# Unread matmuls added on TensorE at four places of a two-layer decoder

### What does this kernel compute?

```python
x = x + _L0_attn_ref(_layernorm(x), ...)            # 16 heads of 8
x = x + _L0_xattn_ref(_layernorm(x), ctx, ctx, mask, ...)
x = x + _L0_ffn_ref(_layernorm(x), ...)             # 8 experts, 2 for each row, 256 hidden
x = x + _L1_attn_ref(_layernorm(x), ...)            # 16 heads of 64, rotary, causal: "wide attention"
x = x + _L1_xattn_ref(_layernorm(x), ctx, ...)      # context scores, then context mix
x = x + _L1_ffn_ref(_layernorm(x), ...)             # 8 experts, 1 for each row, 512 hidden, gelu
return x

# two-expert network, expert e, at most 256 rows:
y = (xin @ W[e]) * silu(xin @ V[e]) @ W_out[e]
# last network:
h = gelu(x @ w1[e] + b1[e]); y = h @ w2[e] + b2[e]
```

### What does the change do?

A helper issues matmuls of the 128 x 128 identity with 512 columns of a weight that lies in SBUF, into a PSUM bank whose contents nobody reads. It is called at four places: eight matmuls ahead of the two-expert network's first transpose; ten at that network's end, once its last transposed tile and the first loaded group of result tiles are there; eight after wide attention's last tile; and eight ahead of the last network's first transpose.

```diff
+def keep_busy(pe, k, bank, count):
+
+    for _ in range(count):
+        pe.matmul(bank, k.ident[:], k.l1_wv[:, 0], start=True, stop=True)
...
 def two_expert_ffn(nc, k):
...
+            keep_busy(pe, k, ps_h[1][:, 0].rearrange("p f c -> p (f c)"), 8)
             for i in range(NE + 2):
                 if i < NE:
                     transposes(i)
...
                 if i >= 2:
                     output(i - 2)
+            pe.wait_ge(xt_ready, NE)
+            pe.wait_ge(k.choice_loaded[0], 32)
+            keep_busy(pe, k, ps_t[:], 10)
...
 def wide_head_attention(nc, k):
...
             pipeline(pe, NT, step, LAST, 2, 8)
+            pe.wait_ge(crossed[1], NT)
+            keep_busy(pe, k, ps_qk[:, 0], 8)
...
 def one_expert_ffn(nc, k, out_rows):
...
+            keep_busy(pe, k, ps_h[1][:].rearrange("p f c -> p (f c)"), 8)
             pipeline(pe, NS, step, 4)
```

### Where does the old version spend its time?

One profiled execution on the slowest core, in us unless ns is written; L12 is line 12 of the kernel. 1 busy time (PEld: TensorE's weight loads), 2 busy tenths in 40 slices (PEclk: granted clock), 3 DMA queues, 4 the chain that ended last, 5 costly groups with the idle time before them and its releaser, 6 DMA issues. The chain is left out here.

```text
span 1987.5 us, 71172 instructions
## 1 busy us (share of the span) xinstructions
PE 1693.1 (85%) x28815; PEld 1399.2 (70%) x28815; DVE 1482.8 (75%) x3075; ACT 959.5 (48%) x2013; POOL 1389.1 (70%) x1184
## 2 busy tenths in 40 slices
PE   4999997899999837499999999999999689367676
PEld 3777776677777735388788888888888569356665
DVE  6888887688887682588889888888888566855564
ACT  3677775577776332345555434434344351234443
POOL 3777775677776345498988888888888339666665
PEclk9999999799998866799999999999999789678998
DMA  8500000000000041300000000000000147422211
GB/s 225 222 2 0 0 0 1 20 18 15 16 15 6 1 127 34 95 24 23 21 21 0 0 0 0 0 0 0 0 0 0 28 145 234 146 75 62 61 57 45
DMA packets 97199, 86.52 MB, mean 44 GB/s; under 512 B 12174, under 2 KB 83920, under 8 KB 96320
## 3 DMA queue, kind: packets, MB, share of 16 engines
q1 hardware_dynamic: 82688, 63.73, 10.4%
q0 software_dynamic: 6704, 15.61, 2.7%
q10 hardware_dynamic: 7696, 5.71, 1.1%
HBM read 58.77 MB, written 26.71 MB: 43 GB/s over the span
## 5 line engine op out<-in xcount | busy, mean ns | idle before, releaser
L1334 POOL TENSOR_TENSOR wa_rot<-wa_rot,wa_cross 128x1024 f32<-128x1024 f32 x128 | 308.4, 2409 | 55.2 <-DVE wa_cross L1546 55.2
L1543 DVE TENSOR_TENSOR wa_rot<-wa_ps_qk,cos 128x1024 f32<-128x1024 f32 x128 | 155.7, 1216 | 48.4 <-PE wa_ps_qk L1400 48.4
L1499 ACT COPY wa_pt<-wa_ps_svt 128x1024 f32<-128x1024 f32 x64 | 64.9, 1015 | 246.6 <-PE wa_ps_svt L1436 246.6
L391 POOL TENSOR_TENSOR sa_sd<-sa_sd,sa_mx 128x1024 f32<-128x1024 f32 x64 | 121.7, 1901 | 81.5 <-DVE sa_mx L606 81.5
L391 POOL TENSOR_TENSOR ca_sd<-ca_sd,ca_mx 128x1024 f32<-128x1024 f32 x64 | 121.7, 1901 | 69.4 <-DVE ca_mx L606 69.4
L1340 POOL TENSOR_TENSOR wa_sd<-wa_sd,wa_mx 128x1024 f32<-128x1024 f32 x64 | 121.8, 1902 | 49.5 <-DVE wa_mx L1559 49.5
L1400 PE MATMUL wa_ps_qk<-wa_xt,l_wq 128*128 128x128 f32 x1024 | 132.4, 283 | 4.7 <-DVE wa_cross L1546 0.7
L2210 DVE TENSOR_REDUCE m_wt<-l_ffn 128x1156 f32 x71 | 96.3, 1357 | 53.1 <-DVE m_y L2220 21.5
L1400 PE MATMUL wa_ps_qk<-wa_xt,l_wk 128*128 128x128 f32 x1024 | 133.4, 284 | 2.9 <-DVE wa_cross L1546 2.9
L2195 ACT ACTIVATE m_hid<-m_h,m_wt 128x128 f32<-128x128 f32 x284 | 81.0, 368 | 106.8 <-PE m_h L2167 71.6
L2167 PE MATMUL m_h<-m_xt,m_wt 128*128 128x128 f32 x568 | 87.9, 303 | 51.7 <-issue 42.9
(11 more groups left out here) (337 smaller groups left out, 4814.4 us busy)
## 6 DMA issues: line engine op xcount, KB each, us to landing
choice_dram<-sa_zero_rows SPq DMA_DIRECT2D x16, 512.0 KB, 14.9
choice<-choice_dram SPq DMA_DIRECT2D x32, 256.0 KB, 3.3
x_res<-in_x_dram SPq DMA_DIRECT2D x16, 256.0 KB, 6.7
ca_ctx_t<-in_ctx_t_dram SPq DMA_DIRECT2D x64, 64.0 KB, 1.8
c_index<-in_index_dram SPq DMA_DIRECT2D x2, 2048.0 KB, 7.9
xn_dram<-c_xn SPq DMA_DIRECT2D x16, 256.0 KB, 3.6
cs_ctx_t<-in_ctx_t_dram SPq DMA_DIRECT2D x16, 256.0 KB, 2.9
ctx<-in_ctx_dram SPq DMA_DIRECT2D x16, 256.0 KB, 4.9
```

The source lines that it names most:

```text
L391: pool.tensor_tensor(sd[:, v % 4], sd[:, v % 4], mx[:, v % 4].unsqueeze(2).to_broadcast([P, H0, SEQ]), ALU.subtract).then_inc(sub_ready, 1)
L1334: pool.tensor_tensor(rot[n][:, v % 2], rot[n][:, v % 2], cross[n][:], ALU.add)\
L1543: dve.tensor_tensor(rot[n][:, v % 2].rearrange("p f j t -> p (f j) t"), src.rearrange("p f j t -> p (f j) t"), bc(k.cos[:], 1, 2 * QUADS), ...
```

### What were the times without the change?

| what | value |
|---|---|
| median of three executions | 1993.99 us (1993.80 to 1995.07) |
| the profiled execution | 1989.31 us, its span 1987.5 us |
| mean granted clock of TensorE | 0.93 |
| busy share: TensorE matmul, VectorE, ScalarE, GpSimd | 85%, 75%, 48%, 70% |
| two-expert network | about 755 to 814 us |
| wide attention | about 814 to 1574 us |
| last network | about 1749 to 1980 us |
| granted clock, 750 to 755, 805 to 810, 810 to 815 us | 0.50, 0.50, 0.50 |
| granted clock, 1560 to 1570, 1570 to 1580, 1580 to 1590 us | 0.97, 0.54, 0.50 |
| granted clock, 1740 to 1750, 1750 to 1760, 1760 to 1770 us | 0.58, 0.57, 1.00 |

### What did the forecast say?

TensorE was taken to idle at four places, with the next work starting at half clock; delays against full-clock gains of -0.5, +1.5, -1.5 and +2 us summed to +1.5 us: 1995.5 us, range 1988 to 2001 us.

### Did it help?

The kernel needs nearly the same time, 0.37% more.

With the unread matmuls the kernel took 2002.62 us (median of 10, 1994.96 to 2004.15) against 1993.89 us before (median of 10, 1990.63 to 1995.93): ratio 1.0037, 95% interval 1.0024 to 1.005, which is 7.4 us (0.0037 x 1994) with 4.8 to 10.0 us as its interval. The change made the kernel slower. The profiled execution took 1999.06 us with a span of 1997.2 us, 9.7 us more than before.

What follows compares the result with a forecast made beforehand.

Steps and rivals of the forecast that it cites:

- what the full clock would give back: After the unread matmuls: 3 us in wide attention's query and key projections, some 2.5 us in the context scores.
- Prices: 512-column matmul: about 1.8 us at half clock, 0.9 us at full; clock rises some 4 us after steady work begins.
- Begin of the two-expert network: Eight matmuls there: hidden values start later but at full clock, first output ready at about the old time; -0.5 us.
- End of the two-expert network: Ten matmuls there: block ends 4.5 us later, the query and key projections give back 3 us; +1.5 us.
- End of wide attention: Eight matmuls after it: 1 us lost at the block's end, some 2.5 us won in context scores; -1.5 us.
- Last network: Eight matmuls ahead of its first transpose, for which gather 4 waits; half-clock work returns part; +2 us.
- The way to slower that was named: Clock falls again at once, only delays of 4.5 + 1 + 3 us stay: 2002 us; slower by over 0.2%: 0.30.

Runs made afterwards that it cites:

- the repeated change: The whole change run again with no edit, beside the kernel holding TensorE with copies; against the kernel before: 2005.06 us, ratio 1.0035 (1.0020 to 1.0049).

### Why the prediction missed

**What the prediction said.** The change would cost 1.5 us, no real difference: 1995.5 us, with 1988 to 2001 us as the range. Measured were 2002.62 us, 0.37% over before. The main cause is one that the prediction had itself, with too small a net: unread matmuls that outlast the idle time they fill. The step that failed is what the full clock would give back, 3 us in wide attention's first projections and 2.5 us in the context scores; in the trace of the change about 1 us and 0.4 us came back. Ten at the end of the two-expert network ran 5.4 us past VectorE's last scales and delayed wide attention by as much; eight ahead of the last network delayed its first scatter by 2.5 us. With the first of these alone the kernel was slower by a ratio of 1.0020 (1.0007 to 1.0032), with the second alone by 1.0018 (1.0004 to 1.0031), with the two other places alone by 1.0002 (0.9987 to 1.0017). The three sum to 1.0040, the whole change measured 1.0037; each has an interval of 0.0013 or more to either side, so the parts fit, and that they fit so well is luck. A kernel that held TensorE at the same two places with ScalarE copies, without an unread matmul, was slower by a ratio of 1.0036 (1.0023 to 1.0050).

**Prices, right.** A matmul of 512 columns was put at 1.8 us at half clock and 0.9 us at full, and the clock's rise at 4 us after steady work begins. The ten took 11.33 us (11 forecast), the eight from half clock 8.7 to 8.8 us (9 forecast); the rise came 3.3, 5.0 and 3.4 us after the first at the three places that began at half clock.

**Begin of the two-expert network, right.** Forecast was -0.5 us. The first scatter came 16.59 us after the stage's start, 16.52 us before: nothing. The mechanism was as forecast: the hidden values started 2.1 us later, but each of their groups of four matmul records took 1.03 us, where the first three had taken 1.91 to 1.92 us, which made it good. GpSimd's gathers didn't set this time; it stood idle for 3.22 us ahead of the first scatter (3.17 us before), waiting for the copied output.

**End of the two-expert network, the step that failed.** The prediction took a block end 4.5 us late and 3 us given back, since both the query and the key projection would run at full clock: +1.5 us. The stage grew by 5.3 us, and only about 1 us came back: from the start of wide attention the second tile's scores began after 29.89 us instead of 30.81 us. The query projection took 2.75 us instead of 3.38, but the key projection 3.78 us instead of 3.56: the clock was back at 0.50 from about 823.1 us, 4 us before the key projection began. With the ten matmuls alone the profile had the full clock for longer, and 2.4 us came back, still short of 3 us. This place alone measured +4.0 us (1.4 to 6.4), 2.5 us more than the forecast. The Trainium skill, "TensorE: Matmul & The Clock Gate", section "What's actually happening", says that half clock is the default state and that activity releases it; the trace agrees, since the granted clock reads 0.50, then 1.00 under the unread matmuls and 0.50 again when TensorE has been mostly idle behind them.

**End of wide attention, the gain didn't come reliably.** Forecast was 1 us lost and 2.5 us won, -1.5 us. About 0.7 us was lost at the block's end, and the stage of context scores and mix became 0.4 us shorter. The first transposes there ran at full clock, but the work behind them was at half clock from about 1584.2 us until about 1597.9 us. Before, the work of that stage was at half clock from its first matmul, at 1575.3 us, to about 1591.4 us; the slow stretch was mostly moved, not removed. In the profile of the repeated change the clock lasted until about 1594.3 us and the stage became 2.5 us shorter, just what was forecast. So the size was possible, and what was wrong is that it was counted in full. With the eight ahead of the two-expert network and these eight alone the time was within noise of before (1.0002), and no run had this place by itself.

**Last network, undersized.** Forecast was +2 us; alone it measured +3.6 us (0.8 to 6.2), so the forecast lies inside the interval. The mechanism was right in the trace of the whole change: the fifth gather, whose buffer comes free with the first transpose, waited 3.50 us for it. With TensorE held by copies there, and the clock at half behind it, the first scatter was 3.4 us late in place of 2.5 us, though TensorE was free 1.07 us sooner in the stage: the full clock gives back at least 0.9 us here, and not the whole delay.

**The way to slower that was named.** It was that the clock falls again at once and only the delays stay, with 2002 us. That is what happened, almost: the clock fell soon, and most of the delays stayed. It should have been the main case; the range ended at 2001 us, below the 2002 us of this case, although a slower kernel had been given a chance of 0.30. The trace of before had the sign: the clock rose by itself near 820.0 us, in wide attention's first query projection, and was back at 0.50 near 823.4 us, when the key projection had just begun, after TensorE had waited 2.47 us for VectorE. It fell again near 837 us. A full clock at the start of that stage had been lost before within the two projections on which the forecast counted.

**Fewer matmuls.** With four instead of ten, and three instead of eight ahead of the last network, the ratio was 0.9991 (0.9975 to 1.0007): the loss was the length of these unread matmuls. That fewer of them gain anything isn't shown.

### What carries over to other kernels?

Work that is only there to raise an engine's clock must end before the engine is next needed, and ahead of a point where all engines meet that means before the slowest other engine is done. Count its first part at the half-clock price (of the ten matmuls, 5.0 of 11.33 us ran there). Then ask whether the next stage keeps the engine busy by itself; where its first tiles waited for other engines, as here, the clock was lost again 2 to 9 us after the unread matmuls, and what came back changed from one profile to the next (0.4 or 2.5 us at the same place). A gain that depends on this is not to be counted in full against a delay that is certain. A trial that keeps the engine waiting for as long but without the work (here a wait for copies of another engine that nobody reads) separates the delay from the gain.

### What did the runs show of the hardware?

The granted clock didn't fall at a fixed time after the unread matmuls. With the whole change they ended at 819.10 us and at 1580.18 us, and the clock was back at 0.50 near 823.1 us and 1584.2 us. With the ten alone they ended at 817.24 us and it fell near 825.1 us; in the repeat of the whole change they ended at 1585.36 us after wide attention, and it fell near 1594.3 us. In each case TensorE had first stood idle for 1.5 to 2.1 us and then worked with gaps. Gaps alone didn't decide it either: before, the clock read 1.00 from 827 to 837 us while TensorE was busy for 6.73 of these 10 us. The runs don't show a rule for the fall.

The mean granted clock is no measure of gain: it was 0.937 after and 0.93 before, and the slower kernel had the higher one.
